# Experts five chunks behind, gated from PSUM by VectorE; state kept in PSUM; weights prepared inside the loop

### What does this kernel compute?

```python
xn = layernorm(x)                                  # x: (8, 1024, 256)
v = xn @ Wkv[256:].T + bkv[256:]
def step(W, xt, vt):                               # one of 1024 steps, in order
    y = xt @ W.T
    return W - eta * 2 / (8 * 256) * ((y - vt).T @ xt), y
s = scan(step, W0, xn, v)
gate = normalized top 6 of softmax(xn @ router_w.T + router_b)
out = sum(xn @ expert_w[e] * gate[:, e] for e in range(16)) / max(sum(gate), EPS) + EPS * sum(top_p)
return x + s * silu(out)
```

### Which lines change?

The experts of chunk j run in iteration j+5 and are gated in j+6 by VectorE straight from PSUM (two banks, freed by the gating). ScalarE's copy of them and the ring z_raw go, as do the two gatings on GpSimd. The state accumulates in a PSUM bank: the gradient of a scaled error is added to it, and ScalarE copies it to SBUF. The 8th products move into a part of t_bank. Groups are of four chunks up to chunk 60. TensorE's, ScalarE's and VectorE's orders change, more warming products stand in the prologue, and the weights are prepared in iterations 1 to 4, with fillers in place of the experts that are not due yet.

```diff
-PAIRS = 48
+PAIRS = 60
-EXPERT_ITER = [j + (j < CHUNKS - 1) for j in range(CHUNKS)]
+EXPERT_LAG, GATE_LAG = 5, 6
+GATE_ITER = [j + GATE_LAG for j in range(CHUNKS)]
...
-            def experts_out(j):
-                act.wait_ge(experts_done, j + 1)
...
+            def error_scaled(j):
+                act.wait_ge(err_done, j + 1)
...
+                nc.scalar.activation(err_scaled[:, j % 2, :], err_ps, ACT.Copy, scale=neg_g[:]).then_inc(step_ready, 1)
+            def update(j):
+                act.wait_ge(grad_done, j + 1)
+                act.wait_ge(state_ready, j + 1)
+                nc.scalar.activation(state, state_ps.rearrange("p (h c) -> p h c", h=HALVES),
+                                     ACT.Copy).then_inc(state_ready, 1)
...
             for k in range(1, LAST_ITER):
+                product4_out(k + PROD4)
+                error_scaled(k)
...
+                    turned_squares_out(k + SQUARE)
+                error_out(k)
+                update(k)
+                eighths_out(k + PROD4)
...
-            def update(j):
-                dve.wait_ge(grad_done, j + 1)
-                dve.wait_ge(state_ready, j + 1)
-                nc.vector.scalar_tensor_tensor(out=state, in0=grad_ps.rearrange("p (h c) -> p h c", h=HALVES),
-                                               scalar=neg_g[:], in1=state, op0=ALU.mult,
-                                               op1=ALU.add).then_inc(state_ready, 1)
             def gate_experts(j):
-                dve.wait_ge(experts_ready, j + 1)
+                dve.wait_ge(experts_done, j + 1)
...
-                nc.vector.tensor_tensor(prod[:, j % 3], z_raw[:, j % Z_RING],
+                nc.vector.tensor_tensor(prod[:, j % 3], e_bank[j % E_BANKS][:],
...
+                if k == 1:
+                    weight_norms()
+                if k == 2:
+                    for m in range(7):
+                        scale_op(m)
+                if k == 3:
+                    high_weights(0)
+                    high_weights(1)
...
+            def fill():
+                words = ident[:].bitcast(FP16)
+                nc.tensor.matmul(e_bank[0][:, 0:4, :], words[:, 0:P], words[:, 0:P], start=True, stop=True)
...
-                ins = nc.tensor.matmul(grad_ps[:, h * COLS:(h + 1) * COLS],
-                                       xs[:, j % X_RING, h * P:(h + 1) * P], err[:, j, :], start=True, stop=True)
+                ins = nc.tensor.matmul(state_ps[:, h * COLS:(h + 1) * COLS],
+                                       xs[:, j % X_RING, h * P:(h + 1) * P], err_scaled[:, j % 2, :],
+                                       start=False, stop=True, skip_group_check=True)
...
                 if piece == 0 and j >= E_BANKS:
-                    pe.wait_ge(experts_ready, j - E_BANKS + 1)
+                    pe.wait_ge(gated, j - E_BANKS + 1)
...
-            keep_warm(12)
+            keep_warm(34)
...
                 memory_half(k, 0)
                 beside(0)
                 memory_half(k, 1)
                 beside(1)
+                product4(k + PROD4)
+                beside(2)
+                errors(k)
+                beside(3)
                 if chunk(k + TURN):
                     transposes(k + TURN)
...
             memory_half(CHUNKS - 1, 0)
+            experts(CHUNKS - 6, 4)
...
+            for j in range(CHUNKS - 5, CHUNKS):
+                for piece in range(PIECES):
+                    experts(j, piece)
```

More of the change, by code:

```diff
@@ L43 @@
 NORM, TURN, GRAM, SQUARE, PROD4 = 5, 4, 3, 2, 1
-EXPERT_ITER = [j + (j < CHUNKS - 1) for j in range(CHUNKS)]
 MARKED, CHOSEN, GATES = 1, 2, 3
[L49 to L53, removed]
+EXPERT_LAG, GATE_LAG = 5, 6
+GATE_ITER = [j + GATE_LAG for j in range(CHUNKS)]
+DIRECT = CHUNKS - 1
 SUM_ITER = [GATE_ITER[j] + (j < DIRECT) for j in range(CHUNKS)]
 SILU_ITER = [SUM_ITER[j] + 1 for j in GROUP_END]
-BESIDE = [CHUNKS - 5, CHUNKS - 3]
 LAST_ITER = CHUNKS - 1
-OUT_ITER = [n + 2 if n + 2 < LAST_ITER or n + 1 >= LAST_ITER else n + 1 for n in SILU_ITER]
-STATS_ITER = [0 if j < 14 else 1 if j < 16 else j // GROUP * GROUP - 14 + j % GROUP // 2 for j in range(CHUNKS)]
+OUT_ITER = [n + 2 for n in SILU_ITER]
+STATS_ITER = [-1 if j < 8 else 0 if j < 14 else 1 if j < 16 else j // GROUP * GROUP - 14 + j % GROUP // 2 for j in range(CHUNKS)]
 X_RING = 8
-Z_RING = 10
+T_RING = 10
 S_RING = 6
@@ L230, in program @@
         p4_done = sem("p4_done")
+        p4s_done = sem("p4s_done")
         m4_ready = sem("m4_ready")
@@ L285, in chunk @@
             return 0 <= j < CHUNKS
[L288 to L296, removed]
+        G52, G56, G60, G62 = range(GROUPS - 4, GROUPS)
         def group_after(k, lag):
@@ L489, in _ @@
                     unscaled_choice(g)
-                for j in range(DIRECT):
-                    if GATE_ITER[j] == k:
-                        pairs(j)
+                if chunk(k - GATE_LAG):
+                    pairs(k - GATE_LAG)
                 if chunk(k + TURN):
                     low_part(k + TURN)
-                for j in range(QUARTERED):
-                    if GATE_ITER[j] == k:
-                        quarters(j)
+                if chunk(k - GATE_LAG):
+                    quarters(k - GATE_LAG)
                 for g in range(GROUPS):
@@ L507, in _ @@
                         output(g)
+                if k == 3:
+                    scaled_weights(0)
+                    scaled_weights(1)
+                if k == 4:
+                    low_weights(0)
+                    low_weights(1)
                 for n in range(EARLY_NORMS, len(NORM_GROUPS)):
@@ L511, in _ @@
                             newton_step(n, i)
-            gate_beside(CHUNKS - 5)
             unscaled_choice(G60)
+            pairs(CHUNKS - 7)
+            quarters(CHUNKS - 7)
             shift_logits(G62)
-            pairs(CHUNKS - 5)
-            before_silu(G56)
[L519 to L524, removed]
+            before_silu(G52)
+            readout(G52)
+            pairs(CHUNKS - 6)
+            quarters(CHUNKS - 6)
+            unscaled_choice(G62)
+            product(G52)
+            pairs(CHUNKS - 5)
+            quarters(CHUNKS - 5)
+            output(G52)
+            readout(G56)
+            pairs(CHUNKS - 4)
+            quarters(CHUNKS - 4)
+            before_silu(G56)
+            readout(G60)
             pairs(CHUNKS - 3)
+            quarters(CHUNKS - 3)
             product(G56)
             output(G56)
-            readout(G60)
             readout(G62)
             before_silu(G60)
-            product(G58)
-            output(G58)
+            pairs(CHUNKS - 2)
+            quarters(CHUNKS - 2)
             product(G60)
@@ L633, in _ @@
             turned_squares_out(0)
+            normalize(2)
             fourths_out(0)
             squares_out(1)
+            turned_high(2)
+            turned_squares_out(1)
             product4_out(0)
-            turned_squares_out(1)
-            normalize(2)
+            turned_full(2)
             eighths_out(0)
             fourths_out(1)
-            turned_high(2)
-            turned_full(2)
             normalize(3)
             product4_out(1)
+            error_scaled(0)
+            turned_high(3)
+            eighths_out(1)
             error_out(0)
-            eighths_out(1)
-            turned_high(3)
+            squares_out(2)
+            update(0)
             turned_full(3)
-            squares_out(2)
             turned_squares_out(2)
             normalize(4)
-            normalize(5)
             fourths_out(2)
@@ L665, in _ @@
                     turned_full(k + TURN)
-                if chunk(k + PROD4):
-                    eighths_out(k + PROD4)
+                if chunk(k + SQUARE):
+                    turned_squares_out(k + SQUARE)
+                error_out(k)
+                update(k)
+                eighths_out(k + PROD4)
+                if chunk(k + SQUARE):
+                    fourths_out(k + SQUARE)
+                for g in group_after(k, MARKED):
+                    exponent(g)
                 if chunk(k + NORM):
                     normalize(k + NORM)
[L670 to L677, removed]
                 for g in range(GROUPS):
@@ L684, in _ @@
             exponent(G62)
[L685 to L688, removed]
+            for g in (G52, G56, G60, G62):
                 tanh(g)
@@ L984, in _ @@
                 newton_op(1, m)
-                if m == 3:
-                    masked_gram(1)
-                if m == 6:
-                    second_factor(0)
+                if m == 0:
+                    masked_gram(0)
             scaled_deviations(1)
+            masked_gram(1)
+            first_state()
+            second_factor(0)
+            statistics(8)
             third_factor(0)
-            first_state()
-            high_weights(0)
-            fourth_factor(0)
             second_factor(1)
             residual(0)
-            high_weights(1)
+            fourth_factor(0)
+            masked_gram(2)
             third_factor(1)
```

(146 more changed lines are left out.)

103 lines of the change are left out of this document (38 added, 65 removed).

### What did one profiled run look like?

The page is one execution under the profiler, slowest core; times in us unless marked ns, Lnnn a source line. Parts: engine busy times, 40 slices in busy tenths (PEclk is TensorE's granted clock), DMA queues, the critical chain, the costliest instruction groups (busy, mean ns, idle before and its releaser), DMA issues.

```text
span 297.0 us, 9640 instructions; the slowest of 8 cores (292.3 to 297.0 us)
## 1 busy us (share of the span) xinstructions
PE 267.3 (90%) x2800; PEld 255.6 (86%) x2800; DVE 252.6 (85%) x1174; ACT 183.9 (62%) x682; POOL 208.0 (70%) x478
## 2 busy tenths in 40 slices
PE   6389999999999999999999999999999898999920
PEld 6378999999999999989999899989998898999820
DVE  0798566889999989998999989998989998888995
ACT  1325567666767676667777676767666676665420
POOL 3045362486868876798769785997679987877683
PEclk9685799999999999999999999999999999999995
DMA  3899700000000000000000000000000000000000
GB/s 90 245 302 319 264 2 3 1 2 3 1 11 3 11 2 11 2 10 4 1 12 2 10 3 12 1 11 3 10 3 11 2 2 11 12 7 7 8 1 18
DMA packets 4658, 10.67 MB, mean 36 GB/s; under 512 B 1664, under 2 KB 3328, under 8 KB 3712
## 3 DMA queue, kind: packets, MB, share of 16 engines
q1 hardware_dynamic: 4176, 9.44, 10.3%
q10 hardware_dynamic: 432, 0.63, 0.8%
HBM read 9.02 MB, written 1.05 MB: 34 GB/s over the span
## 4 chain that ended last, share of the span: by engine, by line
PE 55%; DVE 31%; issue 6%; POOL 3%; DMA 2%; ACT 1%; DVEq 0%; POOLq 0%
PE e_bank L1227 17%; PE chain_bank L1193 10%; DVE prod L855 5%; PE chain_bank L1207 4%; PE t_bank L1112 3%; DVE total L915 3%; PE factor_bank L1170 3%; DVE acc L921 3%; PE power_bank L1156 3%; PE factor_bank L1164 3%; DMA x_all<-x_rows 2%; PE power_bank L1145 2%; DVE state_vr L844 2%; PE chain_bank L1201 2%; DVE stats L781 2%
## 5 line engine op out<-in xcount | busy, mean ns | idle before, releaser
L1227 PE MATMUL e_bank<-w_hi,xt_lo 128*128 128x256 f16 x256 | 68.6, 274 | 0.0
L408 POOL TENSOR_TENSOR pair<-prod 128x256 f32<-128x256 f32 x62 | 46.8, 755 | 27.1 <-DVE prod L855 27.1
L1227 PE MATMUL e_bank<-w_lo,xt_hi 128*128 128x256 f16 x256 | 65.1, 273 | 0.0
L1227 PE MATMUL e_bank<-w_hi,xt_hi 128*128 128x256 f16 x256 | 64.8, 276 | 0.0
L376 POOL TENSOR_TENSOR xt_lo<-xt,xt_hi 128x256 f16<-128x256 f32 x64 | 42.8, 669 | 26.2 <-ACT xt L574 24.1
L568 ACT ACTIVATE xt_hi<-t_bank 128x256 f16<-128x256 f32 x64 | 24.5, 383 | 46.5 <-PE t_bank L1112 46.5
L1193 PE MATMUL chain_bank<-state_vr,xt 128*128 128x80 f32 x256 | 44.9, 272 | 6.6 <-DVE state_vr L844 5.5
L1193 PEld LDWEIGHTS chain_bank<-state_vr,xt 128*128 128x128 f32 x256 | 38.8, 195 | 11.0 <-DVE state_vr L844 10.6
L855 DVE TENSOR_TENSOR prod<-z_raw,gate 128x512 f32<-128x512 f32 x62 | 43.3, 700 | 0.1
L555 ACT ACTIVATE xs<-x_all,shift,root 128x256 f32<-128x256 f32 x64 | 37.9, 596 | 2.0 <-DVE shift L740 1.5
L562 ACT ACTIVATE z_raw<-e_bank 128x512 f32<-128x512 f32 x64 | 37.6, 588 | 0.6 <-PE e_bank L1227 0.5
(11 more groups left out here) (117 smaller groups left out, 850.0 us busy)
## 6 DMA issues: line engine op xcount, KB each, us to landing
x_all<-x_rows SPq DMA_DIRECT2D x7, 1024.0 KB, 16.6
x_all<-x_rows SPq DMA_DIRECT2D x1, 768.0 KB, 4.5
out_rows<-z_sum SPq DMA_DIRECT2D x12, 64.0 KB, 1.7
w_raw<-experts ACTq DMA_DIRECT2D x1, 512.0 KB, 7.7
x_all<-x_rows SPq DMA_DIRECT2D x1, 256.0 KB, 7.1
out_rows<-z_sum SPq DMA_DIRECT2D x8, 32.0 KB, 1.5
state_raw<-state_t ACTq DMA_DIRECT2D x1, 80.0 KB, 7.1
bias_eta<-bias ACTq DMA_DIRECT2D x1, 24.5 KB, 4.6
```

Source lines behind the costliest of these rows:

```text
L408: nc.gpsimd.tensor_tensor(pair[:, j % 3].rearrange("p e c -> p (e c)"), prod[:, j % 3, 0:half].rearrange("p e c -> p (e c)"), prod[:, j % ...
L1227: ins = nc.tensor.matmul(bank[:, own, :], x, w[:, own, :], start=(piece == 0), stop=(piece == PIECES - 1), skip_group_check=True)
```

### What were the times without the change?

| | before |
|---|---|
| median of 3 runs | 299.69 us (299.6 to 300.38) |
| profiled execution, its own time | 298.83 us |
| its span on the slowest core | 297.0 us |
| TensorE (PE) busy | 267.3 us, 90% |
| VectorE (DVE) busy | 252.6 us, 85% |
| GpSimd (POOL) busy | 208.0 us, 70% |
| ScalarE (ACT) busy | 183.9 us, 62% |

### What happened to the run time?

The edit cost 5.0% of the run time.

The kernel after takes 313.88 us (median of 4 runs, 312.09 to 315.35), the kernel before 299.64 us beside it: a ratio of 1.050, 95% interval 1.046 to 1.054. The change makes the kernel slower by 14.2 us.

The account below looks back on a forecast made before the run. The loop was taken as bound by TensorE's fixed order of products and by VectorE, which releases it. The sum 299.7 - 7 - 2 - 4 + 1.5 gave about 288 us, range 280 to 299.5.

Parts of the forecast that it names:

- The update off VectorE gives 7 us back: Loop: taking the state update out of VectorE's queue returns 7 of the 10.6 us that memory-product weight loads waited.
- Fillers in the first iterations win 2 us: First iterations: five chunks of twelve of experts' pieces move to the end, narrower fillers replace them; about 2 us won.
- The end costs 1.5 us: Behind the loop: most added products fit beside routing, but VectorE gates more chunks there itself; 1.5 us lost.
- The prologue wins 4 us: Before the loop: later weight preparation shortens VectorE's queue, more warming products raise TensorE's clock; about 4 us won.
- The rival: expert banks freed only by the gating stall TensorE: Loop: gating-freed banks stall TensorE some 0.4 us in half the iterations, ending near 304 us; slower was given 0.18.

### Why was the prediction wrong?

The prediction was 288 us, faster by 11.7; the kernel took 313.88 us, slower by 14.2. The main cause is the place that the change gives the errors in TensorE's fixed order: two expert pieces and one product behind the second memory product. From the start of that memory product to the errors' start, TensorE, VectorE's residual and the signals between them take 0.77 us. The work left in between fills 0.57, so TensorE stands still 0.20 us, and the errors' step is 0.08 us longer behind the wait: an iteration at whose start VectorE is not late went from 3.74 to 4.05 us. Put into the kernel before by itself, this place (with ScalarE's copies in the same order) made it 11.6 us slower, 298.98 to 310.59 us, with the same 0.77 us and iterations of 4.02 us. Between the 11th and the 51st update it took 168.1 us, the kernel after 167.9 and the kernel before 159.5.

- **The update off VectorE gives 7 us back.** This is the step that failed. The wait of 10.6 us that the memory product had for the update is gone, as forecast, but the time did not come back: with the errors in the new place, the kernel before, its update still on VectorE, and the kernel after, with all the rest of the change, differ by 0.2 us in the 40 iterations in the middle. The prediction did see that the errors now stand earlier and still wait for VectorE's residual, but it priced this as a rest of 3.6 us of the old wait, where it is a new loss of about 0.28 us in each of 62 iterations, some 17 us. In the iterations in which VectorE is late, the fourth product's weight loads also waited more, 6.9 us in all against 4.2. How far the errors stood behind the memory product could be read before the change: 0.90 us filled, of which the transposes (0.22 us) and one piece (0.11 us) go.
- **VectorE's order is not the cause.** The change puts the masking of the Gram matrix just ahead of the residual on VectorE, which looked like the hold. With the masking back at the head of the iteration the stretch from the first to the last update took 260.6 us against 260.3.
- **Moving pieces about does not win it back.** One piece more ahead of the errors cut their wait from 18.3 to 13.3 us, but the stretch from the first to the last update only by 2.2 us. With three more, and the Gram products moved ahead of the gradient, the wait vanished and that stretch grew to 264.4 us, in the main because the fourth power then waited 13.9 us for ScalarE's copy of the turned squares. Whether some other order of the kernel after meets both ways is open. The nearest one, the transposes back ahead of the errors, was not tried. The eighth products now lie in the transposes' PSUM bank, VectorE reads them there in every iteration, and what keeps the transposes behind that reading is the errors' wait for its result; ahead of the errors they would need that wait themselves. In the iteration of the kernel after that was laid out in steps, the reading ended 0.28 us before the place where the transposes would then start (115.40 against 115.68 us). The Trainium skill, page "PSUM — Partial Sum Buffer", section "PSUM bank collisions raise a hardware error", says that two engines must be kept apart by bank and quadrant and not by address; no run here shows a collision.
- **Fillers in the first iterations win 2 us.** Nothing of it is seen. From the second to the eleventh update the kernel before took 35.3 us and the kernel after 37.8, 0.28 us more in each of the nine iterations, which is what the errors' place costs. No run tells the fillers apart from the weights that VectorE prepares in these iterations.
- **The end costs 1.5 us.** It cost 6.1: from the last update to the end of the span 16.5 us became 22.6. The term counted TensorE and VectorE only. GpSimd adds up the products of all of the last chunks but one, pair by pair; without these additions the end fell to 19.4 us. With the last group's logits and one gating moved forward it fell to 21.3. The remainder was not settled: TensorE's experts still waited 3.9 us for gatings in the run without additions.
- **The prologue wins 4 us.** On most cores it did. TensorE's granted clock stayed at 1.00 up to 32 us on six of the eight cores, where before the change it had been 0.50 to 0.79 on seven between 24 and 32 us, and the second update, the first that lies wholly behind the prologue, came at a median of 29.8 us instead of 34.4. But the time is that of the slowest core. There the second part of x landed only at 13.3 us, TensorE stood still from 15.1 to 17.0 us for VectorE's masking, its granted clock then fell to 0.50, and the second update came at 34.6 us, against 36.2 on the slowest core before: 1.6 us won. On core 4 that part of x landed at 13.0 us, TensorE stood still for 1.4 us instead of 1.9, its clock stayed at 1.00, and the first update came at 24.8 us instead of 28.9. In all four runs of the kernel after, the slowest core is the one with the lowest mean clock, 0.965 to 0.978. The median core's span grew from 295.6 to 307.0 us, by 11.4 of the slowest core's 14.8; the rest is that core's larger lag.
- **The rival: expert banks freed only by the gating stall TensorE.** It gave the right direction, but the wrong cause. Between 32 and 280 us no such wait is listed; all 4.9 us of it lie behind the loop.

### What carries over to other kernels?

Where an engine runs a fixed order, what stands between a product and the next product that depends on it through another engine is cover, and it has a length: read the round trip (here 0.77 us) and the cover (0.90 us) from one iteration of the trace before moving anything out of that gap. A loss of 0.28 us in each of 62 iterations outweighs a wait of 10 us that occurs only in the busy ones. Filling one gap from another only moved the cost in both trials here. And a wait that disappears from the list is not time won: look at the length of the iterations in the middle of the loop.

### What did the runs show of the hardware?

Where VectorE was not late, the round trip was the same in four kernels: from the second memory product's start to the errors' start 0.77 us in the kernel after, in the kernel before with the errors near, with one piece more, and, with VectorE's masking first, from 114.54 to 115.31 us. That is 0.35 us of product, 0.24 us of residual and 0.18 us of signalling and start. Where VectorE was late it was longer: 1.23 us in the next iteration of the kernel after (119.44 to 120.67).

An fp16 expert piece between two fp32 products does more than its own work. The transposes took a step of 0.21 us behind a piece, and 0.25 to 0.26 us straight behind the errors; the memory product's first half 0.18 us behind a piece, and 0.26 us straight behind another fp32 product. The shorter fp16 products of the Gram matrix (steps of 0.06 us against 0.11) do this less well: the gradient's first half took 0.15 us behind a piece and a start in time, and 0.20 us straight behind them. The errors' step was 0.14 us in time and 0.22 us behind a wait. The Trainium skill, page "TensorE: Matmul & The Clock Gate", section "Step-by-step: what each phase is for", says that TensorE pulls the next weight load ahead while a product runs; the traces agree as far as these steps show it, with loads of 0.19 us beside a step of only 0.14 us for the errors in a filled order, and steps 0.04 to 0.09 us longer behind a wait or without a piece in front.
